# Moving two normalising operations, a split of weights and a copy to other engines, and adding matmuls

**Profiler page.** One profiled execution on the slowest core, in us unless ns is written; L12 is line 12 of the kernel. 1 busy time (PEld: TensorE's weight loads), 2 busy tenths in 40 slices (PEclk: granted clock), 3 DMA queues, 4 the chain that ended last, 5 costly groups with the idle time before them and its releaser, 6 DMA issues. The chain is left out here.

```text
span 344.6 us, 9431 instructions
## 1 busy us (share of the span) xinstructions
PE 281.0 (82%) x3541; PEld 249.6 (72%) x3541; DVE 235.8 (68%) x489; ACT 213.6 (62%) x461; POOL 151.6 (44%) x208
## 2 busy tenths in 40 slices
PE   0198486888887987788865769979999999999993
PEld 0174364776775876667553659979999999999992
DVE  1443684798896799667853575478888888874662
ACT  1536436687686688568943648546666666665562
POOL 4002393687685778575863167820000000001772
PEclk9999956898799699969985689999999999999998
DMA  7961159333224060505050012320222222210254
GB/s 268 213 170 32 41 130 385 118 91 106 80 68 117 8 179 8 154 3 154 10 163 0 3 47 95 107 78 29 69 70 67 70 67 72 59 33 25 70 155 144
DMA packets 25983, 32.38 MB, mean 94 GB/s; under 512 B 4279, under 2 KB 21818, under 8 KB 25683
## 3 DMA queue, kind: packets, MB, share of 16 engines
q1 hardware_dynamic: 23363, 23.00, 24.4%
q0 software_dynamic: 2288, 6.69, 5.7%
q10 hardware_dynamic: 288, 2.10, 1.5%
HBM read 21.72 MB, written 9.17 MB: 90 GB/s over the span
## 5 line engine op out<-in xcount | busy, mean ns | idle before, releaser
L1269 DVE TENSOR_TENSOR hp<-hf,hp 128x384 f16<-128x384 f32 x78 | 44.6, 575 | 30.2 <-ACT hf L1128 28.4
L1091 POOL DMA_INDIRECT w1stage<-sorted_outputs,row x16 | 16.3, 1017 | 95.9 <-DMA sorted_outputs<-yo 91.3
L1125 ACT ACTIVATE hp<-p_h 128x384 f16<-128x384 f32 x78 | 38.4, 492 | 25.4 <-PE p_h L1336 25.2
L1336 PE MATMUL p_h<-tokT,w1d 128*128 128x128 f16 (+1 forms) x690 | 42.9, 219 | 0.0
L1336 PEld LDWEIGHTS p_h<-tokT,w1d 128*128 128x128 f16 (+1 forms) x690 | 40.1, 97 | 0.0
L1128 ACT ACTIVATE hf<-p_h 128x384 f32<-128x384 f32 x78 | 38.0, 487 | 0.0
L1361 PE MATMUL p_y<-w2d,hp 128*128 128x192 f16 x414 | 37.9, 246 | 0.0
L1361 PEld LDWEIGHTS p_y<-w2d,hp 128*128 128x128 f16 x414 | 34.5, 98 | 0.0
L1336 PE MATMUL p_h<-xhT,w1s 128*128 128x128 f16 (+1 forms) x480 | 31.5, 225 | 0.8 <-DVE ohc L1176 0.8
L1336 PEld LDWEIGHTS p_h<-xhT,w1s 128*128 128x128 f16 (+1 forms) x480 | 29.8, 101 | 0.9 <-DVE ohc L1176 0.9
L1361 PE MATMUL p_y<-w2s,hp 128*128 128x192 f16 x288 | 27.1, 250 | 3.2 <-DVE hp L1269 3.2
(11 more groups left out here) (181 smaller groups left out, 633.5 us busy)
## 6 DMA issues: line engine op xcount, KB each, us to landing
w2stage<-in_L_ffn_W_dram SPq DMA_DIRECT2D x9, 576.0 KB, 5.3
w1stage<-in_L_ffn_W_dram SPq DMA_DIRECT2D x9, 384.0 KB, 3.4
w1stage<-in_L_ffn_W_dram SPq DMA_DIRECT2D x18, 192.0 KB, 4.1
sorted_tokens<-xhT POOLq DMA_DIRECT2D x1, 2944.0 KB, 15.2
tok<-sorted_tokens SPq DMA_DIRECT2D x23, 128.0 KB, 2.2
sorted_outputs<-yo SPq DMA_DIRECT2D x23, 96.0 KB, 1.6
xin<-in_x_dram SPq DMA_DIRECT2D x8, 192.0 KB, 5.1
out_dram<-outc SPq DMA_DIRECT2D x8, 192.0 KB
```

The lines of the kernel that those rows point to most:

```text
L1091: pool.indirect_dma_start(out=sel[:, t % GB, :], out_offset=None, in_=ys, in_offset=bass.IndirectOffsetOnAxis(ap=row[:, t:t + 1], axis=0)) ...
L1125: act.activation(hp[:, n % 2, 0, HF * h:HF * h + HF, :], p_h[n % 2][h][:, 0:HF * T].rearrange("p (f t) -> p f t", f=HF), ACT.Gelu, scale=1 ...
L1269: dve.tensor_tensor(hp[:, n % 2, 1, HF * h:HF * h + HF, :], hf[:, n % 2, h, :].rearrange("p (f t) -> p f t", f=HF), hp[:, n % 2, 0, HF * h ...
L1336: mm = pe.matmul(p_h[n % 2][f // HF][:, (f % HF) * T:(f % HF + 1) * T], w[0:rows, a, f * 128:(f + 1) * 128], xT[0:rows, b, :], start=(m == ...
```

**Timings so far.**

| what | value |
|---|---|
| time, median of 3 runs | 347.41 us (347.41 to 349.61) |
| the profiled execution's own time / its span | 346.37 us / 344.6 us |
| mean granted clock of TensorE | 0.913 |
| busy over the span: PE / DVE / ACT / POOL | 281.0 / 235.8 / 213.6 / 151.6 us |
| busy from 60 to 80 us: PE / DVE / ACT / POOL | 17.79 / 16.84 / 15.31 / 15.89 us |
| from 80 to 180 us, mean of one: normalising operations L676 / L758 on DVE | 845 / 685 ns |
| from 80 to 180 us, mean of one: W1's L600 / L602 / L603 on ACT | 836 / 523 / 827 ns |
| from 80 to 180 us, mean of one: W1's L473 / L478 on POOL | 973 / 916 ns |
| from 80 to 180 us: PE's wait for the normalisation (L913 for DVE L741) | 11.8 us, 10 times |

**Reference program.**

```python
x = x + attention(_ln_c(x))          # 12 heads, windows of 8 x 8, bias by relative position
t = _to_tokens(x)
xt = _ln_t(t)
routes = argmax(softmax(xt @ Ws + bs)); p = max(softmax(...))
h = gelu(einsum('td,edf->tef', xt, W1) + b1)      # nine experts, 192 -> 768
out = einsum('tef,efd->ted', h, W2) + b2          # 768 -> 192
final = where(routes == 0, out[:, 0], p * out[routes] + (1 - p) * out[:, 0])
x = _from_tokens(t + final)
```

**Patch.** The two normalising operations (`normed`, `xh`) become ScalarE activations with a scale and a bias; the bias, minus mean times inverse deviation, is a third small operation on GpSimd. Of W1, ScalarE writes the high parts directly from the raw buffer and scales only the HI half; GpSimd makes the low part of HI alone, and VectorE that of MIX, behind `normalise`. The copy of the 64 rows to BIAS is a transfer that SyncE issues ahead of the next load of W1, for which SyncE now also waits for VectorE's part. TensorE runs matmuls of ones into unused columns of a bank ahead of three of its waits. The diff, cut to its core:

```diff
-        ACT_PROGRAM = (("keep_x", 0), ("keep_attendedT", 5), ("keep_values_0", 1), ("split", 0),
-                       ("keep_queries", 1), ("keep_xhT", 7), ("exponentials", 3), ("xh_high", 6), ("split", 0),
+        ACT_PROGRAM = (("keep_x", 0), ("keep_attendedT", 5), ("keep_values_0", 1), ("xh", 6), ("split", 0),
+                       ("keep_queries", 1), ("normed", 0), ("keep_xhT", 7), ("exponentials", 3), ("xh_high", 6), ("split", 0),
                        ("keep_normedT", 0), ("weightsT_0", 3))
         DVE_PROGRAM = (("statistics_1", 0), ("keep_values_1", 1), ("weightsT_1", 4),
-                       ("residual", 5), ("xh", 6), ("normed", 0), ("head_blocks", 1), ("add_bias", 2),
-                       ("normalise", 4), ("keep_logits", 7), ("row_max", 2))
+                       ("residual", 5), ("head_blocks", 1), ("add_bias", 2),
+                       ("normalise", 4), ("split", 0), ("keep_logits", 7), ("row_max", 2))
...
                     sp.wait_ge(w1_hi, 2 * e)
                     sp.wait_ge(w1_lo, 2 * e)
+                    sp.wait_ge(w1_mix_lo, 2 * e)
+                    sp.dma_start(w1s[0:LC, e - 1, BIAS, :], w1s[0:LC, e - 1, MIX, :]).then_inc(tail_copied, 16)
                 packed(w1stage, W1[e], w1_loaded)
...
-                pool.tensor_tensor(r, r, minus_half[:, :], ALU.pow).then_inc(done, 1)
+                pool.tensor_tensor(r, r, minus_half[:, :], ALU.pow).then_inc(powered, 1)
+                pool.wait_ge(powered, t + 1)
+                pool.tensor_scalar(shift[:, ln, t % 2:t % 2 + 1], mv[:, ln, t % 2, 0:1], r, -1.0, ALU.mult, ALU.mult
+                                   ).then_inc(done, 1)
...
                 if k < 2:
-                    pool.wait_ge(w1_hi, 2 * e + k + 1)
+                    pool.wait_ge(w1_scaled, 2 * e + k + 1)
                     c = slice(k * FF // 2, (k + 1) * FF // 2)
                     pool.tensor_tensor(w1s[:, e, LO, c], w1stage[:, HI, c], w1s[:, e, HI, c], ALU.subtract
-                                       ).then_inc(w1_low0, 1)
-
-                    pool.wait_ge(w1_low0, 2 * e + k + 1)
-                    mix = w1s[LC:128, e, MIX, c]
-                    pool.tensor_tensor(mix, w1stage[LC:128, MIX, c], mix, ALU.subtract).then_inc(w1_lo, 1)
-                    pool.wait_ge(w1_lo, 2 * e + k + 1)
+                                       ).then_inc(w1_lo, 1)
...
+            def normed(t):
+                act.wait_ge(shift1, t + 1)
+                if t >= 1:
+                    act.wait_ge(xnT_mm, t)
+                act.activation(xn[:, :], x2[:, t, :], ACT.Identity, bias=shift[:, 0, t % 2:t % 2 + 1],
+                               scale=rstd[:, 0, t % 2:t % 2 + 1]).then_inc(xn_ready, 1)
+
+            def xh(t):
+                act.wait_ge(shift2, t + 1)
+                if t >= 1:
+                    act.wait_ge(xh_hi, t)
+                    act.wait_ge(xh_lo, t)
+                act.activation(xhf[:, :], x2[:, t, :], ACT.Identity, bias=shift[:, 1, t % 2:t % 2 + 1],
+                               scale=rstd[:, 1, t % 2:t % 2 + 1]).then_inc(xh_ready, 1)
...
-                    act.activation(w1stage[:, :, c], w1stage[:, :, c], ACT.Copy, scale=SF).then_inc(w1_scaled, 1)
-                    act.wait_ge(w1_scaled, 2 * e + k + 1)
-                    act.activation(w1s[0:LC, e, BIAS, c], w1stage[0:LC, MIX, c], ACT.Copy)
-                    act.activation(w1s[:, e, HI:MIX + 1, c], w1stage[:, :, c], ACT.Copy).then_inc(w1_hi, 1)
+                    act.activation(w1s[:, e, HI:MIX + 1, c], w1stage[:, :, c], ACT.Copy, scale=SF).then_inc(w1_hi, 1)
+                    act.wait_ge(w1_hi, 2 * e + k + 1)
+                    act.activation(w1stage[:, HI, c], w1stage[:, HI, c], ACT.Copy, scale=SF).then_inc(w1_scaled, 1)
...
-            def normed(t):
-                dve.wait_ge(rstd1, t + 1)
-                if t >= 1:
-                    dve.wait_ge(xnT_mm, t)
-                dve.scalar_tensor_tensor(out=xn[:, :], in0=x2[:, t, :], scalar=mv[:, 0, t % 2, 0:1],
-                                         in1=rstd[:, 0, t % 2:t % 2 + 1].to_broadcast([128, C]),
-                                         op0=ALU.subtract, op1=ALU.mult).then_inc(xn_ready, 1)
...
+            def split_mix(e, k):
+                if k < 2:
+                    dve.wait_ge(w1_hi, 2 * e + k + 1)
+                    c = slice(k * FF // 2, (k + 1) * FF // 2)
+                    mix = w1s[LC:128, e, MIX, c]
+                    dve.scalar_tensor_tensor(out=mix, in0=w1stage[LC:128, MIX, c], scalar=SF, in1=mix, op0=ALU.mult,
+                                             op1=ALU.subtract).then_inc(w1_mix_lo, 1)
...
+            def busy(bank, first, count):
+
+                width = (512 - first) // 64
+                for _ in range(count):
+                    pe.matmul(bank[:, first:512], ident16[:, :],
+                              ones16[:, 0:64].unsqueeze(1).to_broadcast([128, width, 64]), start=True, stop=True)
+
...
             def normed_to_channels(t):
+                bank_read("normed_to_channels", t, P_N_READ)
+                busy(p_n, 2 * T, 1)
                 pe.wait_ge(xn_ready, t + 1)
-                bank_read("normed_to_channels", t, P_N_READ)
...
             def attended_to_channels(t):
+                bank_read("attended_to_channels", t, P_N_READ)
+                busy(p_n, 2 * T, 5)
                 pe.wait_ge(o_norm, t + 1)
-                bank_read("attended_to_channels", t, P_N_READ)
...
             def logits(t):
+                bank_read("logits", t, P_X_READ)
+                busy(p_x, C, 1)
                 pe.wait_ge(xhT_ready, t + 1)
-                bank_read("logits", t, P_X_READ)
```

More of the change, by code:

```diff
@@ L167, in attention @@
         rstd = sb("rstd", [128, 2, 2], F32)
+        shift = sb("shift", [128, 2, 2], F32)
         minus_half = sb("minus_half", [128, 1], F32)
@@ L231, in attention @@
         w1_hi = sem("w1_hi")
-        w1_low0 = sem("w1_low0")
+        w1_mix_lo = sem("w1_mix_lo")
+        tail_copied = sem("tail_copied")
         w1_zeroed = sem("w1_zeroed")
@@ L244, in attention @@
         rstd1a = sem("rstd1a")
-        rstd1 = sem("rstd1")
+        rstd1b = sem("rstd1b")
+        shift1 = sem("shift1")
         xn_ready = sem("xn_ready")
@@ L270, in attention @@
         rstd2a = sem("rstd2a")
-        rstd2 = sem("rstd2")
+        rstd2b = sem("rstd2b")
+        shift2 = sem("shift2")
         xh_ready = sem("xh_ready")
@@ L397, in _ @@
             sp.wait_ge(w1_loaded, 16 * 3 * NE)
+            sp.wait_ge(tail_copied, 16 * (NE - 1))
             sp.wait_ge(w2_loaded, 16 * NE)
@@ L445, in softmax_shift, with inverse_deviation @@
                                    ALU.subtract).then_inc(s_sub, 1)
-            def inverse_deviation(t, ln, eps, ready, shifted, done):
+            def inverse_deviation(t, ln, eps, ready, added, powered, done):
                 r = rstd[:, ln, t % 2:t % 2 + 1]
                 pool.wait_ge(ready, t + 1)
-                pool.tensor_scalar(r, mv[:, ln, t % 2, 1:2], eps, None, ALU.add).then_inc(shifted, 1)
-                pool.wait_ge(shifted, t + 1)
-                pool.tensor_tensor(r, r, minus_half[:, :], ALU.pow).then_inc(done, 1)
+                pool.tensor_scalar(r, mv[:, ln, t % 2, 1:2], eps, None, ALU.add).then_inc(added, 1)
+                pool.wait_ge(added, t + 1)
+                pool.tensor_tensor(r, r, minus_half[:, :], ALU.pow).then_inc(powered, 1)
+                pool.wait_ge(powered, t + 1)
+                pool.tensor_scalar(shift[:, ln, t % 2:t % 2 + 1], mv[:, ln, t % 2, 0:1], r, -1.0, ALU.mult, ALU.mult
+                                   ).then_inc(done, 1)
             def rstd_1(t):
@@ L456, in rstd_1 @@
                     pool.wait_ge(xn_ready, t - 1)
-                inverse_deviation(t, 0, 1e-6, mv1, rstd1a, rstd1)
+                inverse_deviation(t, 0, 1e-6, mv1, rstd1a, rstd1b, shift1)
             def rstd_2(t):
@@ L461, in rstd_2 @@
                     pool.wait_ge(xh_ready, t - 1)
-                inverse_deviation(t, 1, 1e-5, mv2, rstd2a, rstd2)
+                inverse_deviation(t, 1, 1e-5, mv2, rstd2a, rstd2b, shift2)
             def xh_low(t):
@@ L621, in _ @@
                     small_weights()
-                stages(step, ACT_PROGRAM, (keep_x, keep_normedT, keep_queries, keep_values_0, exponentials, weightsT_0,
+                stages(step, ACT_PROGRAM, (keep_x, normed, xh, keep_normedT, keep_queries, keep_values_0, exponentials, weightsT_0,
                                            keep_attendedT, xh_high, keep_xhT), split_high)
@@ L773, in _ @@
                     small_weights()
-                stages(step, DVE_PROGRAM, (statistics_1, normed, head_blocks, keep_values_1, add_bias, row_max,
-                                           weightsT_1, normalise, residual, xh, keep_logits), None)
+                stages(step, DVE_PROGRAM, (statistics_1, head_blocks, keep_values_1, add_bias, row_max,
```

(1 more changed line is left out.)

**Effect.** New time over old: 1.105, so slower.

| | before | after |
|---|---|---|
| time, median | 346.88 us (10 runs) | 385.17 us (10 runs, 379.62 to 388.79) |
| ratio of after to before | | 1.105, 95% interval 1.098 to 1.113 |
| profiled execution: own time / span | 346.37 / 344.6 us | 383.44 / 381.5 us |
| mean granted clock of TensorE over the span | 0.913 | 0.852 |
| granted clock from 60 to 160 us | 0.88 | 0.79 |

The account below looks back on a forecast made before the run. The prediction took the attention stage, about 60 to 180 us, to be bound by a ring across engines, disturbed by W1's reloads. Sum: 347.4 + 10 (later queries) - 2 (clock), about 355 us, range 337 to 369.

Parts of the forecast that it names:

- Slower, because the buffer comes free late: Attention stage: W1's staging buffer comes free at 102.7, 2.5 us later, behind VectorE's mixed low part; slower was given chance 0.61.
- this loop: Attention stage: W1's staging buffer is freed, reloaded, and read by ScalarE ahead of the queries, which disturbs the 7.82 us step.
- The ring: Attention steps: TensorE's projections, ScalarE's query copy, VectorE's masked keys, scores with bias and normalisation, TensorE again; 7.82 us undisturbed.
- the reason given: Attention steps: taking about 1.2 us a step off VectorE hardly shortens the ring, since the masked keys wait for the queries.
- The queries come about 1.5 us later in each of seven reloads, 10 us: Attention stage: load taken up 2.8 us later, 0.4 us of it hidden, ScalarE's split about 0.9 us shorter; adds 10 us.
- TensorE's clock can go either way: I count 2 us back: TensorE's granted clock, with matmuls of ones partly filling its waits: 2 us gained back, mostly in the drain.
- The matmuls of ones fill about half of the wait for the normalisation: TensorE in the attention steps: ones fill about half of that wait, but little of the longer wait at the logits.
- 8 us net: Whole kernel: 10 us more from later queries less 2 us back from TensorE's clock, giving about 355 us.

**Why the prediction was right in direction and wrong in size.**

The main cause of the measured 38 us is the place of one small operation. VectorE's low part of W1's mixed rows, behind the normalisation, is the last reader of W1's staging buffer. So the second to the seventh reload go out 1.6 to 2.2 us after a normalisation begins, where they went out 1.6 to 2.7 us ahead of one, and ScalarE, whose split stands ahead of the copy of the queries, waits for it: 31.7 us in all against 10.6 us before. With that one entry moved ahead of the masked keys, and all else of the change kept, the kernel took 344.6 us, 0.994 of the kernel before; with that operation alone put behind the normalisation in the kernel before, it took 392.5 us.

- **Slower, because the buffer comes free late: right.** The prediction named this loop, and both of these runs show it.
- **The ring (the chain of operations that each step has to pass) hardly gets shorter by taking the normalising operations off VectorE: right, but the reason given holds only in part.** With the low part made early and the matmuls of ones taken out the kernel took 349.7 us, 1.014 (0.996 to 1.032) of the time before, so the relief, part of which the low part takes up again there, bought nothing that can be seen. The reason was that the masked keys wait for the queries. They did so for 4.5 us in three steps before, and for 43.2 us in 13 only where the load is late. The relief itself was read as about 1.2 us a step; the means on record, 845 and 685 ns, make 1.5.
- **"The queries come about 1.5 us later in each of seven reloads, 10 us": mis-sized; this is the first step that failed.** The 1.5 us was a take-up of the load 2.8 us later, less 0.4 us hidden behind ScalarE's new normalising operation, less 0.9 us for its shorter split. Counted from the start of the normalisation in one step of each trace (for the kernel before the step that the forecast used), the load was taken up after 8.6 us against 4.85, 3.7 us later: the tail's transfer cost the load 0.53 us of issue and not 0.3, and the load took 7.0 us to be taken up instead of 6.5 (over the reloads of both traces for which ScalarE waited, this time lies between 4.8 and 7.1 us). The split was 0.7 us shorter. Nothing was hidden: an operation that fits into a wait shortens the idle time, but the load lands no earlier for it. So the queries came 3.0 us later (9.9 us after the normalisation's start against 6.9), twice the forecast. Nor was the single step of the kernel before a usual one: ScalarE already waited 2.66 us there, and its six waits were 4.24, 0.40, 0.18, 2.66, 0.25 and 2.89 us. Over the second to the seventh reload the queries came 9.45 us after the normalisation's start on average, against 5.97 us before: 3.5 us each, 21 us in all, where 10 were forecast. The sum of the waits, 31.7 against 10.6 us, shows the same 21. The first reload did not move (a wait of 4.21 us against 4.24).
- **"TensorE's clock can go either way: I count 2 us back": wrong; this is the second step that failed.** The forecast added the wait and the clock as if one didn't cause the other. A longer wait leaves TensorE idle longer, and the mean granted clock fell from 0.913 to 0.852. With 20 matmuls of ones (their results are not used) in each of five of those waits the clock was 1.00 through them, and the kernel took 365.4 us instead of 385.2 with these five waits as long as before (21.1 against 21.8 us). Of the 19.3 us between the two profiled executions 4.8 lie ahead of the first wait so filled, so the clock's fall cost some 15 to 20 us.
- **"The matmuls of ones fill about half of the wait for the normalisation": wrong, though it moved no time in the end.** They stand behind another wait, for ScalarE's copy of the normed tokens out of the same bank; in the changed kernel that copy ends after the normalisation (0.6 us later in one step of the trace), so the ones delay the transposes by 0.55 us. Put alone on the kernel before they raised the clock from 0.88 to 0.97 in the stage and lengthened its shorter steps, and the time was the same (1.001, 0.993 to 1.008); taken out of the changed kernel they left 384.0 us.

So where 8 us net were forecast, 38 came: some 21 us of the waits themselves and some 15 to 20 us of the clock. Filling the waits undid the second share alone, and the moved entry undid both. These two shares are read from the traces and two runs, and not from a sum that closes to the microsecond.

The Trainium skill, in TensorE: Matmul & The Clock Gate, section "HAM oscillation — how this bites in real kernels", describes a loop in which the wait for each transfer lets TensorE's clock fall, so that every next piece of work begins slow. This case's trace agrees: in the wait for a late load the clock went from 1.00 to 0.50 and the following step took 11.3 us, against 8.75 us where the ones had held the clock.

**What to carry to other kernels.**

When an operation moves to another engine, ask of each buffer that it reads who will now be its last reader, and where in that engine's program: the reload starts from there, however short the operation is. Size the loss from the sum of all such waits in the trace, not from one step that happens to be a bad or a good one, and price a new wait of TensorE twice, once for its length and once for the slow clock behind it: here each was about half of the loss. If an operation's inputs are ready earlier, the place where its engine already waits is the first to try: here one moved entry was worth 40 us (385.2 against 344.6).

**What the runs showed of the hardware that wasn't expected.**

- **VectorE beside GpSimd.** VectorE's low part on 64x384 took 0.55 us where it began while GpSimd was idle, 1.59 us where it began while GpSimd was splitting W2 (both in the changed kernel; the lines below show the second), and, where it was made early, 1.25 us beside GpSimd's split of W1, which itself took 1.23 us instead of 0.91. The Trainium skill, in GPSIMD Engine Reference, section "1. Specifications", says that the two share their interfaces to SBUF and contend when VectorE's instruction has two inputs there, which this one has. The trace agrees.

```profile
81.45 1.27 POOL L488 TENSOR_TENSOR w2s<-w2stage,w2s 128x576 f16<-128x576 f32 x1 [0.38 <-ACT w2s L632]
...
81.55 1.59 DVE L769 SCALAR_TENSOR_TENSOR w1s<-w1stage,w1s 64x384 f16<-64x384 f32 x1
```

- **ScalarE's normalising operation.** With scale and bias read from a column it takes 0.535 us on 128x192, while a copy of that size without them takes 0.355 us (it writes float16, the normalising operation float32; the two weren't compared otherwise). The Trainium skill, in ScalarE: Activation LUTs, section "What ACT_TABLE_LOAD costs", gives about 93 ns for each such pointer operand; two of them make 0.19 us, an estimate by that page, and the traces show 0.18.
- **Matmuls that compute nothing.** Put alone on the kernel before, seven in each step raised the granted clock of the stage from 0.88 to 0.97 and cost as much as they brought (345.25 us, 1.001). In waits that were there anyway, 20 of them in each of five went with 365.4 us instead of 385.2.
